# Adjacency loads placed between feature loads; ternary weights kept off each layer's last group and stored split

**Trace summary.** How to read it: one execution, slowest core, us unless ns; L and a number is a source line. 1 busy time by engine, 2 the same in 40 slices (tenths; PEclk the granted TensorE clock), 3 DMA queues, 4 the chain that set the end, 5 groups by cost and what they waited for, 6 DMA issues and landing times. The chain is left out here.

```text
span 4504.0 us, 62263 instructions
## 1 busy us (share of the span) xinstructions
PE 3628.5 (81%) x16697; PEld 2640.9 (59%) x16698; DVE 2533.4 (56%) x5597; ACT 1394.8 (31%) x4318; POOL 541.1 (12%) x543
## 2 busy tenths in 40 slices
PE   0178886766888888888668919998997999599999
PEld 0145554333555555555442217897896888598988
DVE  9787776887888888888691053333333222422221
ACT  0000000554777777777413221111111000312211
POOL 0000000002444444444240000000000000000000
PEclk9999998998999999999899959999999999799999
DMA  3110000234777777777210055566557554310100
GB/s 128 34 73 28 28 27 21 114 157 177 228 226 227 226 226 226 227 226 226 83 39 0 0 206 173 163 216 217 168 162 273 160 149 121 105 42 23 38 26 22
DMA packets 252779, 586.80 MB, mean 130 GB/s; under 512 B 24841, under 2 KB 120201, under 8 KB 251110
## 3 DMA queue, kind: packets, MB, share of 16 engines
q1 hardware_dynamic: 185829, 339.38, 23.2%
q0 software_dynamic: 66816, 245.68, 16.9%
HBM read 471.28 MB, written 113.69 MB: 130 GB/s over the span
## 5 line engine op out<-in xcount | busy, mean ns | idle before, releaser
L1862 PE MATMUL psA<-adj,x_hi 125*128 125x500 f32 (+1 forms) x2100 | 774.2, 369 | 134.3 <-DMA adj<-adj_d 133.0
L1862 PE MATMUL psA<-adj,x_lo 125*128 125x500 f32 (+1 forms) x2100 | 771.3, 367 | 0.0
L961 POOL DMA_INDIRECT t_kv<-kv_d,t_index x464 | 459.0, 989 | 948.2 <-PE t_psA L1082 530.9
L1082 PE MATMUL t_psA<-t_kv,t_oh 128*125 128x261 f32 x1856 | 459.5, 390 | 91.9 <-DVE acc L1160 56.0
L1862 PEld LDWEIGHTS psA<-adj,x_hi 125*128 125x128 f32 x2100 | 397.9, 189 | 185.7 <-DMA adj<-adj_d 136.2
L1082 PEld LDWEIGHTS t_psA<-t_kv,t_oh 128*125 128x125 f32 x1856 | 339.6, 188 | 270.8 <-issue 184.7
L1059 PE MATMUL t_psQ<-q,t_ohT 125*128 x928 | 447.5, 605 | 31.0 <-issue 30.9
L1004 ACT ACTIVATE t_kv<-t_kv 128x64 f32<-128x64 f32 x1856 | 467.7, 334 | 7.7 <-issue 5.8
L1862 PEld LDWEIGHTS psA<-adj,x_lo 125*128 125x128 f32 x2100 | 397.9, 189 | 46.2
L1956 DVE TENSOR_TENSOR z_lo<-psA,z_hi 128x500 fp32r<-128x500 f32 (+1 forms) x84 | 46.5, 616 | 600.0 <-ACT z_hi L1910 600.0
L1111 DVE TENSOR_TENSOR t_kv<-t_psQ,t_kv 128x1024 f32<-128x1024 f32 x232 | 283.9, 1224 | 91.9 <-PE t_psQ L1059 91.6
(11 more groups left out here) (407 smaller groups left out, 6592.7 us busy)
## 6 DMA issues: line engine op xcount, KB each, us to landing
adj<-adj_d SPq DMA_DIRECT2D x300, 250.0 KB, 2.7
adj<-adj_d SPq DMA_DIRECT2D x225, 188.0 KB, 2.4
adj_d<-slab SPq DMA_DIRECT2D x4, 6250.0 KB
adj_d<-slab SPq DMA_DIRECT2D x3, 4700.0 KB
member<-key_d SPq DMA_DIRECT2D x8, 1664.0 KB, 19.6
hi_d<-st_hi SPq DMA_DIRECT2D x50, 256.0 KB, 2.0
lo_d<-st_lo SPq DMA_DIRECT2D x50, 256.0 KB, 2.3
x_hi<-hi_d SPq DMA_DIRECT2D x10, 1280.0 KB, 8.3
```

Of the source, the lines that this page charges most:

```text
L961: nc.gpsimd.indirect_dma_start(kv[:, 2 * (u % U) + h, :], None, kv_d, bass.IndirectOffsetOnAxis(ap=index[:, u // MAC % 2, col:col + 1], ax ...
L1082: t = nc.tensor.matmul(psA[0:T, a, 0:AH], oh[:, u % U, h, :], kv[:, 2 * (u % U) + h, D + a * AH:D + (a + 1) * AH], start=(h == 0), stop=(h ...
L1862: t = nc.tensor.matmul(psA[:, f, 0:w], xs[k][0:T, s, f * P:(f + 1) * P], ring[0:T, n % AR, 0:w], start=(s == 0 and k == 0), stop=(s == NT ...
```

**Starting point.**

- median of 3 runs: 4510.23 us (4506.4 to 4511.91)
- profiled execution: 4505.83 us, span 4504.0 us
- TensorE busy (matmuls): 3628.5 us, 81%
- VectorE busy: 2533.4 us, 56%
- ScalarE busy: 1394.8 us, 31%
- granted TensorE clock, mean: 0.952
- DMA: 586.80 MB, mean 130 GB/s
- aggregation matmuls of `gcn`: from 2667.6 to about 3807 us
- `swiglu`: from about 3830 us to the end

**Reference program.**

```python
def _gcn_layer(x, row, col, norm, W, b, n):
    h = x @ W
    msg = h[row] * norm[:, None]
    out = jax.ops.segment_sum(msg, col, num_segments=n)
    return out + b
...
def _quantize_weight(w, group_size):        # groups of 128 along a row
    wg = w.reshape(o, i // group_size, group_size)
    scale = jnp.mean(jnp.abs(wg), axis=-1, keepdims=True) + EPS
    wq = jnp.clip(jnp.round(wg / scale), -1.0, 1.0) * scale
    return wq.reshape(o, i)
...
gate = _bitlinear(x, w_gate)                # w_gate, w_up: 1408 x 512
up = _bitlinear(x, w_up)
h = jax.nn.silu(gate) * up
return _bitlinear(h, w_down)                # w_down: 512 x 1408
...
x = x + _L1_gnn_ref(_layernorm(x), edge_index, W1, b1, W2, b2, W3, b3)   # relu after layers 1 and 2
x = x + _L1_ffn_ref(_layernorm(x)[None], w_gate, w_up, w_down)[0]
```

**Change tried.** The adjacency ring has eight slots instead of ten. In the first group the loads of adjacency blocks stand between the loads of feature tiles. The last group of each layer takes no ternary pieces, and the other six take two each. `Ternary` has VectorE make the low part of each transposed piece, and stores high and low parts. `swiglu` loads both parts into their final tiles, with no staging buffers and no splits, and TensorE waits for the weights of each of the eleven steps by itself. In `swiglu` all weight loads, 17.3 MB, are issued right after the first three tiles of features.

```diff
-    wT_d = [dram("wgT_d", [P, KT, FF]), dram("wuT_d", [P, KT, FF]), dram("wdT_d", [P, FT, D])]
+    wT_d = [[dram(f"w{k}T_{part}_d", shape) for part in ("hi", "lo")]
+            for k, shape in (("g", [P, FT, KT, P]), ("u", [P, FT, KT, P]), ("d", [P, FT, D]))]
...
-    NG, NL, AR = len(GROUPS), len(layers), 10
+    NG, NL, AR = len(GROUPS), len(layers), 8
...
         def share(G):
-            return range(2 * G, min(2 * G + 2, len(ternary.pieces))) if G >= 0 else ()
+            L, g = divmod(G, NG)
+            n = 2 * ((NG - 1) * L + g)
+            return range(n, min(n + 2, len(ternary.pieces))) if G >= 0 and g < NG - 1 else ()
...
             for n in range(AR):
                 load_adjacency(n)
-            load_bias(0)
             for i in range(4, NT):
                 load_x0(i)
+                if i >= 5:
+                    load_adjacency(AR + i - 5)
+            load_bias(0)
             load_bias(1)
...
-                        if NT * G + s + AR < pieces:
+                        if NT - 5 <= NT * G + s < pieces - AR:
                             load_adjacency(NT * G + s + AR)
...
                         add_bias(L, g - 1)
+                    for n in share(NG * L + g - 1):
+                        ternary.low(dve, n)
                     for n in share(NG * L + g):
                         ternary.quantize(dve, n)
...
-        self.w, self.wT = sb("t_w", [P, self.BUFS, wide]), sb("t_wT", [P, 2, wide])
+        self.w = sb("t_w", [P, self.BUFS, wide])
+        self.wT = [sb("t_wT_hi", [P, 2, wide], F32R), sb("t_wT_lo", [P, 2, wide], F32R)]
...
-        _, to, g0, groups, m = self.pieces[n]
-        sp.wait_ge(self.placed, n + 1)
-        sp.dma_start(to[:, g0:g0 + groups, m * P:(m + 1) * P],
-                     self.wT[:, n % 2, 0:groups * P].rearrange("p (g k) -> p g k", g=groups)).then_inc(self.w_out[n % 2], 16)
+        w, to, g0, groups, m = self.pieces[n]
+        sp.wait_ge(self.halved, n + 1)
+        for k in range(2):
+            at = to[k][:, g0:g0 + groups, m * P:(m + 1) * P] if w is self.w_down else to[k][:, m]
+            sp.dma_start(at, self.wT[k][:, n % 2, 0:groups * P].bitcast(F32).rearrange("p (g k) -> p g k", g=groups)
+                         ).then_inc(self.w_out[n % 2], 16)
...
-            pe.wait_ge(self.placed, n - 1)
+            pe.wait_ge(self.halved, n - 1)
...
-        self.nc.scalar.copy(self.wT[:, n % 2, 0:wide], self.ps[:, n % 2, 0:wide]).then_inc(self.placed, 1)
+        self.nc.scalar.copy(self.wT[0][:, n % 2, 0:wide], self.ps[:, n % 2, 0:wide]).then_inc(self.placed, 1)
+
+    def low(self, dve, n):
+        dve.wait_ge(self.placed, n + 1)
+        wide = self.pieces[n][3] * P
+        self.nc.vector.tensor_tensor(self.wT[1][:, n % 2, 0:wide], self.ps[:, n % 2, 0:wide],
+                                     self.wT[0][:, n % 2, 0:wide].bitcast(F32), ALU.subtract).then_inc(self.halved, 1)
...
-        raw = sb("w_raw", [P, RAW, QF])
...
-            def load_weights(some):
-                for n in some:
-                    w, q = pieces[n]
-                    if n >= RAW:
-                        sp.wait_ge(wlo, n - RAW + 1)
-                    sp.dma_start(raw[:, n % RAW, :], part(wT_d[w], q)).then_inc(w_in[n % RAW], 16)
+            def load_weights():
+                for f in range(FT):
+                    for w in range(2):
+                        for k in range(2):
+                            sp.dma_start(wT[w][k][:, f].bitcast(F32), wT_d[w][k][:, f]).then_inc(w_in[f], 16)
+                for k in range(2):
+                    sp.dma_start(wT[2][k][:].bitcast(F32), wT_d[2][k]).then_inc(down_in, 16)
...
-                if isinstance(g, int) and g == 0:
-                    load_weights(range(early, len(pieces)))
...
-            load_weights(range(early))
+            load_weights()
...
-            def split_weights(n):
-                w, q = pieces[n]
-                dve.wait_ge(whi, n + 1)
-                nc.vector.tensor_tensor(part(wT[w][1], q), raw[:, n % RAW, :], part(wT[w][0], q).bitcast(F32),
-                                        ALU.subtract).then_inc(wlo, 1)
...
-                    if isinstance(g, int) and g == 0 and early + f < len(pieces):
-                        split_weights(early + f)
...
+                    if isinstance(g, int) and g == 0:
+                        pe.wait_ge(w_in[f], 64)
                     for ps, w in ((psG, wT[0]), (psU, wT[1])):
                         for k in range(KT):
-                            t = product3(nc, ps[:, s, 0:cols], [p[:, k, f * P:(f + 1) * P] for p in w],
+                            t = product3(nc, ps[:, s, 0:cols], [p[:, f, k, :] for p in w],
                                          [p[:, k, 0:cols] for p in yT], k == 0, k == KT - 1)
                     t.then_inc(gu, 1)
...
-                    pe.wait_ge(wlo, len(pieces))
+                    pe.wait_ge(down_in, 32)
...
-            pe.wait_ge(wlo, early)
...
```

More of the change, by code:

```diff
@@ L2013, in __init__ @@
     def __init__(self, nc, sem, sb, ph, ident, w_gate, w_up, w_down, wT_d):
-        self.nc, self.ident = nc, ident
+        self.nc, self.ident, self.w_down = nc, ident, w_down
         runs = [(w_gate, wT_d[0], 0, KT, FT), (w_up, wT_d[1], 0, KT, FT)]
@@ L2023, in __init__ @@
         self.ps = ph.enter_context(nc.psum_tensor("t_ps", [P, 2, 512], F32))
-        self.chain, self.quantized, self.turned, self.placed, self.blank = (
-            sem("t_" + k) for k in ("chain", "quantized", "turned", "placed", "blank"))
+        self.chain, self.quantized, self.turned, self.placed, self.halved, self.blank = (
+            sem("t_" + k) for k in ("chain", "quantized", "turned", "placed", "halved", "blank"))
         self.w_in = [sem(f"t_in{r}") for r in range(self.BUFS)]
@@ L2036, in store @@
     def store(self, sp, n):
-        _, to, g0, groups, m = self.pieces[n]
-        sp.wait_ge(self.placed, n + 1)
-        sp.dma_start(to[:, g0:g0 + groups, m * P:(m + 1) * P],
-                     self.wT[:, n % 2, 0:groups * P].rearrange("p (g k) -> p g k", g=groups)).then_inc(self.w_out[n % 2], 16)
+        w, to, g0, groups, m = self.pieces[n]
[4 more added lines that the diff above has]
+                         ).then_inc(self.w_out[n % 2], 16)
     def stored(self, sp):
-        sp.wait_ge(self.w_out[0], 16 * ((len(self.pieces) + 1) // 2))
-        sp.wait_ge(self.w_out[1], 16 * (len(self.pieces) // 2))
+        sp.wait_ge(self.w_out[0], 32 * ((len(self.pieces) + 1) // 2))
+        sp.wait_ge(self.w_out[1], 32 * (len(self.pieces) // 2))
     def clear(self, dve):
@@ L2088, in place @@
         if n >= 2:
-            act.wait_ge(self.w_out[n % 2], 16 * (n // 2))
+            act.wait_ge(self.w_out[n % 2], 32 * (n // 2))
         wide = self.pieces[n][3] * P
-        self.nc.scalar.copy(self.wT[:, n % 2, 0:wide], self.ps[:, n % 2, 0:wide]).then_inc(self.placed, 1)
+        self.nc.scalar.copy(self.wT[0][:, n % 2, 0:wide], self.ps[:, n % 2, 0:wide]).then_inc(self.placed, 1)
[4 more added lines that the diff above has]
+                                     self.wT[0][:, n % 2, 0:wide].bitcast(F32), ALU.subtract).then_inc(self.halved, 1)
 def swiglu(nc, sb_in, ident, eps, wT_d, x3_d, out):
@@ L2099, in swiglu @@
     NG = NT // G
-    RAW, QF = 4, FF // 2
     EARLY_F = 4
@@ L2104, in swiglu @@
         wT = [[sb(f"w{k}T_{part}", shape, F32R) for part in ("hi", "lo")]
-              for k, shape in (("g", [P, KT, FF]), ("u", [P, KT, FF]), ("d", [P, FT, D]))]
+              for k, shape in (("g", [P, FT, KT, P]), ("u", [P, FT, KT, P]), ("d", [P, FT, D]))]
         xt = sb("xt8", [P, G, D])
@@ L2120, in swiglu @@
         x_in, r_in, o_out = ([sem(f"f_{k}{j}") for j in range(G)] for k in ("x_in", "r_in", "o_out"))
-        w_in = [sem(f"f_w_in{r}") for r in range(RAW)]
-        (chain1, chain2, carrier, cleared, whi, wlo, var_ready, std_ready, yT_psum, yhi, ylo, gu, sig, prod, hhi, hlo, d_ready,
+        w_in = [sem(f"f_w_in{f}") for f in range(FT)]
+        down_in = sem("f_down_in")
+        (chain1, chain2, carrier, cleared, var_ready, std_ready, yT_psum, yhi, ylo, gu, sig, prod, hhi, hlo, d_ready,
          o_ready) = (sem("f_" + k) for k in (
-             "chain1", "chain2", "carrier", "cleared", "whi", "wlo", "var_ready", "std_ready", "yT_psum", "yhi", "ylo", "gu",
+             "chain1", "chain2", "carrier", "cleared", "var_ready", "std_ready", "yT_psum", "yhi", "ylo", "gu",
              "sig", "prod", "hhi", "hlo", "d_ready", "o_ready"))
[L2129 to L2133, removed]
         block = ph.enter_context(nc.Block())
@@ L2253, in _ @@
                 low_y(0, j)
-            for n in range(early):
-                split_weights(n)
             over_groups(dve, group)
@@ L2259, in _ @@
         def _(act):
[L2260 to L2263, removed]
             def roots(g, tiles):
```

**Estimate beforehand.** TensorE was taken to set the end, standing still for data or VectorE in three places. Savings of 19 (first group), 9 (layer ends) and 15 (feed-forward), less 1 (ring elsewhere), gave 42 us, so 4468 us; range 4448 to 4490 us.

**Effect.** New time over old: 1.0042, so close to no change.

The changed kernel takes 4529.57 us (median of 6 runs, 4524.72 to 4531.91) against 4510.99 us, a ratio of 1.0042 with an interval of 1.0029 to 1.0054. It is 0.4% slower; 1% faster was forecast (4468 us), and the time lies outside the stated range of 4448 to 4490 us. The profiled execution has a span of 4528.3 us against 4504.0 us: these two executions lie 24.3 us apart, the medians 18.6 us.

The account below looks back on a forecast made before the run.

Parts of the forecast that it names:

- the price of the ring: Ring of 8 for 10 gives up two blocks, 3.6 us at each layer end; elsewhere it costs about 1 us.
- The extra subtractions and stores have slack: VectorE's added subtractions and the added stores of ternary pieces were taken to cost no time; no term in the sum.
- At the layer ends: At two layer ends TensorE's 17.3 us wait for VectorE's ternary quantizing goes; net of the ring, 9 us off.
- the first group: First layer's first group: adjacency loads in turn with feature loads remove most of a 21.8 us wait; 19 us off.
- the feed-forward: At its start the 22.4 us wait for split weights goes; queued weights hold VectorE some 5 us; 15 us off.
- strongest way to the other side: Weights at some 200 GB/s, TensorE standing 40 us in the feed-forward, longer short-ring waits: 4520 us; slower given 0.03.

**Why the prediction was wrong.**

**The main cause is the adjacency ring of 8 in place of 10 slots.** The kernel before with that one number changed went from 4511.5 to 4544.2 us, 32.7 us slower; the changed kernel with ten slots took 4490.4 us, 21.2 us faster than the kernel before, though the change as it stands is 18.6 us slower. So the ring costs 33 us by itself and 40 us beside the rest of the change, and what is left of the change gains some 21 us. About 8 us had been forecast for the ring; with that cost the kernel would have come out faster, so the direction was wrong through this one term.

**The step that failed** is the price of the ring: "gives up two blocks, 3.6 us an end ... elsewhere the ring of 8 costs about 1 us", some 8 us in all. The ring has to bridge two times between groups: until SyncE has worked off the stores and is back at adjacency loads, and until the first new block lands. The forecast counted two blocks of TensorE's time at the two layer ends and set nothing against these two times in the other groups. With the ring alone cut, SyncE was back 19.8 us after an aggregation's end in the last layer, as before the change, and the first new block landed 7.9 us after that, where a load in mid group took 2.3 us. Together that is 27.7 us, against 24.1 us that eight slots lasted; ten had lasted 26.9 us, and the block then came after 27.9 us. So ten slots had nothing to spare in the last layer, and the two taken away cost 13.1 us over its last six groups, and 7.3 and 8.5 us at the layer ends. In the rest of the first two layers the 1 us was right: after the fourth aggregation SyncE's return and the landing came to 19.0 and at most 4.9 us, no wait shows there, and groups 2 to 6 and 9 to 13 lost 0.6 us together. The profile before had the sign: a wait of 1.1 us for adjacency in the last layer, where a bridge with room shows none.

**"The extra subtractions and stores have slack"** was wrong for the stores. They are issued by SyncE between two groups, ahead of the adjacency loads. In the last layer, which had few ternary pieces before, SyncE came back 26.0, 28.2 and 26.0 us after the ends of its second, third and fourth aggregations in place of 23.1, 19.6 and 20.0. With one store a piece in place of two, so that the low parts are missing from the result, the kernel took 4519.9 us, about 10 us less than with both.

**At the layer ends** a gain of 9 us was forecast, on the ground that TensorE's two waits of 8.6 us for VectorE's quantizing go. (17.3 us less 7.2 us for the ring is 10.1; 9 was taken.) The waits went, and the stages lost 5.6 and 11.0 us. This term failed without the ring as well: with ten slots the same two stages took 2.5 us less and 2.3 us more than before, so that nothing came of the 17.3 us. TensorE got earlier to the end of its ring, and SyncE did not come back much earlier: 47.1 us after the aggregation's end against 49.3 us at the first layer end, and 50.2 against 50.1 at the second, because the feature parts' stores and loads and the next weights still had to pass. A wait for VectorE turned into one for adjacency: 17.8 us of it at the first end, 6.2 us before. With the pieces dealt to every group as before, the VectorE waits came back (9.9 us at the first end), the adjacency wait there fell to 9.5 us, and the total came out at 4526.8 us, 3 us from the change. The moving of pieces saved 9.5 us at the layer ends and cost 14.0 us in the last layer.

**Right:** the first group. 19 us were forecast from adjacency loads placed between the feature loads. From its first aggregation matmul it took 50.7 us in place of 72.0, 21.3 us less, with its 21.8 us wait gone and the transfers at 283 GB/s, well below the 375 GB/s that were taken as possible.

**Half right:** the feed-forward. TensorE's start came 22.1 us nearer to the graph stage's end, close to the 22.4 us of its wait for split weights. The cost was foreseen and mis-sized: VectorE would be held up "some 5 us" by the next tiles, queued behind 17.3 MB. It was 11.2 us of wait and 12.9 us of time, and the last of these tiles landed 24.85 us after its issue. With them issued after the sixth step's weights the wait was gone and the kernel took 4516.9 us, 12.7 us less. 9 us net stand against the 15 us forecast. The Trainium skill, page "DMA: Bandwidth & Descriptors", section "Queues, rings and completion order", has it that each DMA engine takes the descriptors of a ring in order; the trace agrees with its 24.85 us, since the adjacency loads of 250 KB, about as large as one of these tiles, land in 2.7 us in the median. What was mis-sized is the length of the queue. It was put at 46 us, at 375 GB/s throughout. From the issue of the first weight load (3872.86) to the landing of the last (3927.0) it took 54 us, 320 GB/s on the mean: 239 GB/s from 3874 to 3880, and 417 only later, from 3900 to 3920. Then came the three tiles, the last at 3933.0, with 122 GB/s from 3930 to 3933; the forecast had no time for them.

**Near by luck:** the forecast's strongest way to the other side ended at 4520 us, 10 us from the result, and named longer waits on the short ring. But most of its loss was weights at 200 GB/s and a stand of 40 us in the feed-forward's first group, where 320 GB/s and 11.2 us were measured.

What was left open: why the ring costs 7 us more beside the rest of the change than alone was not taken apart further. Part of the loss lies beyond the listed waits: with the ring alone cut they grew by 19.4 us where the kernel lost 32.7. One piece of it is that TensorE restarts at a low granted clock after a stand; in the changed kernel it was 0.50, the 1.2 GHz level, in the last 11 us of the stand at the first layer's end and in the 3.1 us after it (3080.9 to 3084). What this costs was not measured by itself. Ten slots together with the earlier tiles were not tried.

**What to carry to other kernels.**

In this kernel the depth of a load ring had to be sized by the longest time in which its issuer is away plus the landing time right after it comes back, not by the landing time in mid stream; read both at the place where the issuer has other work, and before giving up a slot ask what else could make the room (here a staging tile that was idle at that time gave it, and turned 18.6 us of loss into 21.2 us of gain). A wait for one engine that goes away is a gain only if the next thing that the engine needs is not bound by the same stretch of time. When loads are moved from "as buffers come free" to "all at once", look for the small load that now stands behind them, and for who waits for it in program order.

**What the runs showed of the hardware.**

Adjacency loads of 188 KB took 2.3 us from issue to landing in mid group. In the burst after SyncE's return they took 6.4 to 7.9 us in the last layer with the ring alone cut, with 2.75 MB moved in 12 us (3710 to 3722), but at most 4.9 us after the fourth aggregation of the same kernel, and at most 4.2 us in the last layer of the changed kernel, where SyncE came back later. Fully queued weight loads of 2 KB and 22 KB a partition moved 417 GB/s over 20 us with TensorE busy throughout, above the 375 GB/s of a short burst before the change. The Trainium skill, page "DMA: Bandwidth & Descriptors", section "Specifications", gives 435 GB/s as the fabric's ceiling; this stretch comes to 96% of it. The issue of one store of a ternary piece took SyncE 0.39 us when its queue was short and up to 2.35 us right behind others.
